# A graph network with sparse FFN: own rows in order, an earlier look-up, another order of stages

### Which function is being tuned?

```python
# x [50000, 256] f32; 25000 edges, sorted by dst; W1..W3 [256, 256]
def _gcn_layer(x, src, dst, norm, W, b, n_nodes):   # src, dst with one self edge per node
    h = x @ W
    msg = h[src] * norm[:, None]                    # norm = deg^-1/2[src] * deg^-1/2[dst]
    return jax.ops.segment_sum(msg, dst, num_segments=n_nodes) + b
...
n = layernorm(x)
x = x + layer3(gelu(layer2(gelu(layer1(n)))))
# FFN on the sequence layernorm(x), 50000 rows: weights = n @ wr; the top k - 1 (k = 25000) rows:
h = gelu(sel @ w1 + b1)                             # [., 1024]
y = (h @ w2 + b2) * w_sel[..., None]
x = x + zeros.at[sel_idx].set(y)
```

### What was edited?

In the first edge pass the targets' own rows no longer come by a second gather from the normalised rows; they are read in order from `x_dst`, which holds the raw input rows, and ScalarE normalises them (`normalise_own`). Their mean and variance are computed by VectorE in the node pass (`statistics_dst`, `aggregate_dst`, `keep_dst`), when POOL has fetched them; the power is taken by POOL at the start of and during the edge pass. `own` and `dst_row` have seven buffers, where they had four; `xe` shares the memory of `eo`; the loops of the edge passes are unrolled by 28 tiles. In the FFN the look-up of a group runs before the scatter of the one before last, one group further ahead of its fetch. In the node pass PE does the three turns ahead of the three products, and the other engines' stages are put in an order that fits.

```diff
+                    at_least(pool, xs_done, k - 6)
...
-                stages = [(turn_rows(0), 3), (multiply(0), 4), (turn_rows(1), 5), (multiply(1), 6), (turn_rows(2), 7),
-                          (multiply(2), 8)]
+                stages = [(turn_rows(0), 3), (turn_rows(1), 5), (turn_rows(2), 7),
+                          (multiply(0), 4), (multiply(1), 6), (multiply(2), 8)]
...
-                stages = [(high(0), 3), (normalise, 2), (gelu(0), 4), (high(1), 5), (gelu(1), 6), (finish, 12), (high(2), 7)]
+                stages = [(high(0), 3), (high(1), 5), (high(2), 7), (normalise, 2), (gelu(0), 4), (finish, 12), (gelu(1), 6)]
...
-                stages = [(residual, 9), (low(0), 3), (statistics, 0), (low(1), 5), (statistics_x2, LN2), (aggregate, 0, LN2),
-                          (low(2), 7), (add_eps, 0, LN2), (scales, 1, LN2), (route, LN2 + 1)]
...
+                def statistics_dst(k):
+
+                    dve.wait_ge(XD_LD[k.at(7)], 32 * (k.turn(7) + 1))
+                    for s in range(2):
+                        last = v_.bn_stats(stats_dst[:, k.at(2), s, :], xd[:, k.at(7), s, :])
+                    last.then_inc(xs_done, 1)
+
+                def aggregate_dst(k):
+
+                    if k.at(U) == 0:
+                        alone(dve, xc_done, k.turn(U))
+                    alone(dve, xs_done, k.n + 1)
+                    for s in range(2):
+                        last = v_.bn_aggr(mv_turn[:, k.at(U), s, :], stats_dst[:, k.at(2), s, :])
+                    last.then_inc(xm_done, 1)
+
+                def keep_dst(k):
+
+                    last = isinstance(k.n, int) and k.n == PAIRS - 1
+                    if k.at(U) == U - 1 or last:
+                        first = k.n - k.at(U)
+                        dve.wait_ge(xm_done, k.n + 1)
+                        v_.tensor_copy(mv_dst_flat[:, bass.ds(first * 4, (k.at(U) + 1) * 4)],
+                                       mv_turn[:, 0:k.at(U) + 1, :, :].rearrange("p k s c -> p (k s c)")).then_inc(xc_done, 1)
+
+                stages = [(residual, 9), (low(0), 3), (low(1), 5), (low(2), 7), (statistics, 0), (statistics_x2, LN2),
+                          (aggregate, 0, LN2), (add_eps, 0, LN2), (scales, 1, LN2), (route, LN2 + 1)]
...
-                turning(dve, HOOK, NP, stages, U)
+                more = [*stages, (statistics_dst, HOOK, PAIRS - NP), (aggregate_dst, HOOK + 1, PAIRS - NP),
+                        (keep_dst, HOOK + 1, PAIRS - NP)]
+                plain(HOOK, HOOK + U, NP, more, U)
+                turning(dve, HOOK + U, HOOK + 3 * U, more, U)
+                plain(HOOK + 3 * U, HOOK + 4 * U, NP, more, U)
+                turning(dve, HOOK + 4 * U, NP, stages, U)
...
+        dst_row = ring("dst_row", [P, 7, P])
         msg = ring("msg", [P, RING, D])
-        own = ring("own", [P, RING, D])
+        own = ring("own", [P, 7, D])
...
-        xe = ring("xe", [P, RING, D])
+        xe = eo
...
-                plain(0, WARM4, ET, stages(layer), RING)
-                turning(eng, WARM4, ET, stages(layer), RING)
-                plain(ET, ET + last, ET, stages(layer), RING)
+                plain(0, U, ET, stages(layer), U)
+                turning(eng, U, ET, stages(layer), U)
+                plain(ET, ET + last, ET, stages(layer), U)
...
-                    at_least(sp, same_done, v.n - RING + 1)
-                    sp.dma_start(dst_row[:, v.at(RING), :],
-                                 turned_dst[v.n].rearrange("(o e) -> o e", o=1).to_broadcast([P, P])).then_inc(DR_LD[v.at(RING)], 16)
+                    at_least(sp, same_done, v.n - 6)
+                    sp.dma_start(dst_row[:, v.at(7), :],
+                                 turned_dst[v.n].rearrange("(o e) -> o e", o=1).to_broadcast([P, P])).then_inc(DR_LD[v.at(7)], 16)
 
                 def load_own(layer):
                     def stage(v):
-                        at_least(sp, tot_done, total(layer, v) - RING + 1)
-                        sp.dma_start(own[:, v.at(RING), :], ext3[layer][v.n]).then_inc(O_LD[v.at(RING)], 16)
+                        at_least(sp, tot_done, total(layer, v) - 6)
+                        sp.dma_start(own[:, v.at(7), :], (ext3[layer] if layer else x_dst3)[v.n]).then_inc(O_LD[v.at(7)], 16)
...
-                    stages = [(load_own(layer) if layer else load_row, 0), (store_tile(layer), 6)]
-                    plain(0, WARM4, ET, stages, RING)
-                    turning(sp, WARM4, ET, stages, RING)
-                    plain(ET, ET + 6, ET, stages, RING)
+                    stages = [*([] if layer else [(load_row, 0)]), (load_own(layer), 0), (store_tile(layer), 6)]
...
-                def fetch_own(t):
-                    at_least(pool, tot_done, t - RING + 1)
-                    g.indirect_dma_start(out=own[:, t % RING, :], out_offset=None, in_=rows[0],
-                                         in_offset=bass.IndirectOffsetOnAxis(ap=dst_safe[:, t:t + 1], axis=0)
-                                         ).then_inc(OG_LD[t % RING], 16)
-
-                for t in range(ET):
+                def power(c):
+                    cols = slice(c * 4, c * 4 + 4)
+                    g.tensor_tensor(rs_d[:, cols], veps_d[:, cols], minus_half[:, 0:4], ALU.pow).then_inc(powd_done, 1)
+
+                def shift(c):
+                    cols = slice(c * 4, c * 4 + 4)
+                    pool.wait_ge(powd_done, c + 1)
+                    g.tensor_tensor(shift_d[:, cols], minus_d[:, cols], rs_d[:, cols], ALU.mult).then_inc(scd_done, 1)
+
+                fetch(0, 0)
+                fetch(0, 1)
+                pool.wait_ge(e_var, 1)
+                for c in range(2):
+                    power(c)
+                    shift(c)
+                for t in range(2, ET):
                     fetch(0, t)
-                    fetch_own(t)
+                    if t % 4 == 2 and t // 4 + 2 < ET // 4:
+                        power(t // 4 + 2)
+                    if t % 4 == 3 and t // 4 + 2 < ET // 4:
+                        shift(t // 4 + 2)
...
+                def normalise_own(v):
+
+                    alone(act, O_LD[v.at(7)], 16 * (v.turn(7) + 1))
+                    alone(act, scd_done, v.turn(4) + 1)
+                    nc.scalar.activation(own[:, v.at(7), :], own[:, v.at(7), :], ACT.Identity,
+                                         bias=shift_d[:, bass.ds(v.n, 1)], scale=rs_d[:, bass.ds(v.n, 1)]).then_inc(on_done, 1)
+
+                visits(act, lambda layer: [*([] if layer else [(normalise_own, 0)]), (high_tile(layer), 1), (gelu_tile(layer), 2)], 2)
...
+                            dve.wait_ge(on_done, n + 1)
                         else:
-                            dve.wait_ge(O_LD[v.at(RING)], 16 * (rounds(layer - 1, v) + 1))
+                            dve.wait_ge(O_LD[v.at(7)], 16 * (v.turn(7) + layer * (ET // 7) + 1))
...
+                look_up(1, 0)
 
                 def turn_body(t):
                     for k in range(2):
-                        look_up(t + 1, k)
                         fetch(t + 1, k)
+                        look_up(t + 1 + k, 1 - k)
```

More of the change, by code:

```diff
@@ L155, in gnn_ffn @@
         wr_row = held("wr_row", [P, D])
+        mv_dst = held("mv_dst", [P, ET, 2])
         bank = [pb(f"bank{i}") for i in range(8)]
@@ L330, in gnn_ffn @@
         xd = ring("xd", [P, 7, 2, D])
+        stats_dst = ring("stats_dst", [P, 2, 2, 6])
+        mv_turn = ring("mv_turn", [P, U, 2, 2])
         n_last = zeros
@@ L360, in gnn_ffn @@
             "n_ld", "n_step", "n_turned", "n_root", "n_ready", "n_st"))
-        n_line = sem("n_line")
+        n_line, xs_done, xm_done, xc_done = (sem(k) for k in ("n_line", "xs_done", "xm_done", "xc_done"))
         rs_flat, shift_flat, dot_flat = (a[:, :, :].rearrange("p n k -> p (n k)") for a in (rs_all, shift_all, dot_all))
+        mv_dst_flat = mv_dst[:, :, :].rearrange("p t c -> p (t c)")
         pT, pM = bank[0:3], bank[3:6]
@@ L872, in gnn_ffn @@
         own_by = ring("own_by", [P, ET])
-        dst_row = ring("dst_row", [P, RING, P])
+        veps_d = ring("veps_d", [P, ET])
+        rs_d = ring("rs_d", [P, ET])
+        minus_d = ring("minus_d", [P, ET])
+        shift_d = ring("shift_d", [P, ET])
+        dst_row = ring("dst_row", [P, 7, P])
         msg = ring("msg", [P, RING, D])
-        own = ring("own", [P, RING, D])
+        own = ring("own", [P, 7, D])
         tot = ring("tot", [P, 2, D])
@@ L894, in gnn_ffn @@
             "fin3_done"))
-        DR_LD, M_LD, O_LD, OG_LD, XE_LD, E_ST, OUT_ST = (sems(k) for k in (
-            "dr_ld", "m_ld", "o_ld", "og_ld", "xe_ld", "e_st", "oute_st"))
+        e_var, powd_done, scd_done, on_done = (sem(k) for k in ("e_var", "powd_done", "scd_done", "on_done"))
+        M_LD, XE_LD, E_ST, OUT_ST = (sems(k) for k in ("m_ld", "xe_ld", "e_st", "oute_st"))
+        DR_LD, O_LD = sems("dr_ld", 7), sems("o_ld", 7)
         pS, pE, pZ = bank[0:2], bank[2:4], bank[4:6]
@@ L902, in gnn_ffn @@
         ROUNDS = ET // RING
-        WARM4 = 12
```

(26 more changed lines are left out.)

### What did one profiled run look like?

How to read it: one execution, slowest core, us unless ns; L and a number is a source line. 1 busy time by engine, 2 the same in 40 slices (tenths; PEclk the granted TensorE clock), 3 DMA queues, 4 the chain that set the end, 5 groups by cost and what they waited for, 6 DMA issues and landing times. The chain is left out here.

```text
span 4251.5 us, 90955 instructions
## 1 busy us (share of the span) xinstructions
PE 3506.1 (82%) x24452; PEld 3175.9 (75%) x24452; DVE 2733.2 (64%) x8454; ACT 2160.2 (51%) x4331; POOL 2760.2 (65%) x2804
## 2 busy tenths in 40 slices
PE   4998999999996666689989882008999999999997
PEld 4998999999995555578877771007888888888886
DVE  4888888888886556567779996654444444444443
ACT  2776777777774333334447662004444444444443
POOL 4885778778787777755557666765555555555555
PEclk9999999999998999999999996558999999999999
DMA  5987888887664666678879886541111111111110
GB/s 102 215 217 222 301 283 299 288 283 245 204 212 129 183 183 184 184 203 248 241 219 271 259 255 184 176 156 41 40 40 40 40 42 41 41 40 41 40 30 12
DMA packets 506326, 684.06 MB, mean 161 GB/s; under 512 B 100643, under 2 KB 330682, under 8 KB 505822
## 3 DMA queue, kind: packets, MB, share of 16 engines
q1 hardware_dynamic: 398834, 480.54, 36.4%
q0 software_dynamic: 102736, 199.29, 17.8%
q10 hardware_dynamic: 4400, 0.05, 0.1%
HBM read 328.59 MB, written 363.29 MB: 163 GB/s over the span
## 5 line engine op out<-in xcount | busy, mean ns | idle before, releaser
L390 PE MATMUL bank<-w_hi,xt_hi 128*128 128x256 f32 x2352 | 659.2, 280 | 0.0
L392 PE MATMUL bank<-w_hi,xt_lo 128*128 128x256 f32 x2352 | 658.7, 280 | 0.1
L391 PE MATMUL bank<-w_lo,xt_hi 128*128 128x256 f32 x2352 | 656.1, 279 | 0.0
L1694 ACT ACTIVATE hid<-bank,fb_col 128x512 f32<-128x512 f32 x416 | 287.4, 691 | 675.0 <-PE bank L1635 430.8
L976 POOL DMA_INDIRECT msg<-rows,got_src x392 | 401.5, 1024 | 273.8 <-PE bank L1012 234.9
L1737 DVE TENSOR_TENSOR hid_lo<-hid,hid_hi 128x512 fp32r<-128x512 f32 x416 | 282.9, 690 | 455.0 <-ACT hid_hi L1698 455.0
L1012 PE MATMUL bank<-msg,same 128*128 128x256 f32 x1176 | 383.5, 408 | 212.1 <-DVE msg L1115 174.3
L1649 PE MATMUL bank<-f_hi,hid_hi 128*128 128x256 f32 x1664 | 478.5, 288 | 54.6 <-DVE hid_lo L1737 54.6
L741 DVE TENSOR_TENSOR xt_lo<-bank,xt_hi 128x512 fp32r<-128x512 f32 x588 | 401.1, 682 | 140.0 <-ACT xt_hi L632 139.5
L1593 POOL DMA_INDIRECT out_dram<-y,put_i x208 | 255.5, 1228 | 346.2 <-DVE y L1749 313.5
L1115 DVE SCALAR_TENSOR_TENSOR msg<-bank,carry_by,msg 128x256 f32<-128x256 f32 x585 | 284.1, 486 | 303.7 <-DMA msg<-rows,src_i 188.8
(11 more groups left out here) (283 smaller groups left out, 10951.6 us busy)
## 6 DMA issues: line engine op xcount, KB each, us to landing
rows<-hid SPq DMA_DIRECT2D x392, 256.0 KB
rows<-n SPq DMA_DIRECT2D x196, 256.0 KB
rows<-eo SPq DMA_DIRECT2D x392, 128.0 KB
own<-rows SPq DMA_DIRECT2D x392, 128.0 KB
xin<-in_x_dram SPq DMA_DIRECT2D x195, 256.0 KB, 3.3
out_dram<-xin SPq DMA_DIRECT2D x195, 256.0 KB, 4.0
x_dst<-xd SPq DMA_DIRECT2D x98, 256.0 KB, 4.5
xe<-x_dst SPq DMA_DIRECT2D x196, 128.0 KB
```

Of the source, the lines that this page charges most:

```text
L390: nc.tensor.matmul(out_ps, hi(k), whi(k), start=False, stop=False, skip_group_check=True)
L391: nc.tensor.matmul(out_ps, hi(k), wlo(k), start=False, stop=False, skip_group_check=True)
L392: last = nc.tensor.matmul(out_ps, lo(k), whi(k), start=False, stop=(k == KC - 1), skip_group_check=True)
L1694: nc.scalar.activation(hid[:, f % 2, :], pA[f % 2][:, :], ACT.Gelu_apprx_tanh, bias=fb1_col[:, f:f + 1]).then_inc(act_done, 1)
```

### What were the times without the change?

| what | value |
|---|---|
| median of 3 runs | 4234.73 us |
| profiled execution, its span | 4253.27 us, 4251.5 us |
| mean granted clock of TensorE | 0.948 |
| busy PE, DVE, ACT, POOL | 82%, 64%, 51%, 65% |
| DMA packets, bytes | 506326, 684.06 MB |

### What did the forecast say?

POOL's two gathers were taken to bound the first edge pass, late rows the FFN, TensorE the node pass. Terms of -127, -90 and +10 us sum to -207 us, 4028 us; predicted 4030 us, range 3980 to 4105 us.

### Did it help?

Change in run time: -3.6%.

The median went from 4234.02 us (4 runs) to 4084.74 us (4 runs, 4068.53 to 4085.61), a ratio of 0.964 with a 95% interval of 0.9612 to 0.9669. The forecast was 4030 us in a range of 3980 to 4105 us, so the time lies inside, but the parts of the sum are each off, by 16 to 57 us.

A forecast was written before the change was run, and what follows sets the result against it.

The forecast's parts named there:

- the waits behind the late rows: FFN: look-up leaves the chain, so VectorE's waits for `ox` go; 2.1 us x 52 groups, 109 us, 90 us counted.
- with one gather per tile less on POOL: First edge pass: second gather leaves POOL, so a tile takes 1.85 us instead of 2.50 us; over 196 tiles -127 us.
- with some waiting: First edge pass: allowance from the next limits, TensorE and DMA at 1.7 us per tile, to the expected 1.85 us.
- VectorE's extra microsecond: Node pass: statistics add about 1 us to VectorE's 5.2 us busy, still under 6.3 us per iteration; +10 us.
- The rival: Node pass: VectorE reaches 7.0 us, costing 70 us, while both other gains fail: 4305 us; chance of slower 0.03.

The follow-up runs named there:

- second execution: The kernel with the full change, unchanged, run once more beside the kernel before: 4070.55 us against 4251.78 us, ratio 0.9576.

### Why was the prediction right or wrong?

The change made the kernel faster by 149 us, from 4234.02 to 4084.74 us (ratio 0.964, 0.9612 to 0.9669); 4030 us had been forecast, with 3980 to 4105 us as the range. **The main cause of the gain is the FFN's earlier look-up.** With only that reordering put into the old kernel it took 4119.14 us against 4240.47 us, -121.3 us. The first edge pass brought the second gain, 70 us in the first profile and 83 us in a second execution, and the node pass took 29 and 26 us back. What of the edge pass's gain belongs to the gather taken off POOL and what to the seven buffers, the shared memory and the longer unrolling was not measured apart; the second and third edge pass got the seven buffers of `own` too, and the second the unrolling, with their gathers unchanged, and they took as long as before (1033.4 and 1033.9 us with the selection).

- *FFN: the waits behind the late rows go, 109 us, of which 90 us counted.* Right in mechanism, too small; the prediction gives no reason for taking 19 us off. The chain was scatter, look-up, fetch, then VectorE's wait for the fetched rows, 5.8 us per group; VectorE stood in that wait, so both kinds of wait on TensorE followed from it, and all vanished together: with the reordering alone TensorE waited for nobody from 3000 us on. The FFN went from 1369.5 to 1240.5 us. The mis-sized term was the idle time of TensorE per group: its two waits on record, 43.7 and 52.5 us over 46 groups, are 2.1 us, while the gain of 129 us over 52 groups is 2.5 us (2.3 us by the 121.3 us of the medians), of 25.9 us from one group's turns to the next before. A product behind a wait is shown longer, 0.39 us instead of 0.28 us, and the next one starts 0.23 us behind it instead of 0.12 us, so some lost time is counted as busy. The Trainium skill says why such a sum can come out short: in "Perfetto Trace Analysis", section "Tensor Engine Instruction (MATMUL, LD_WEIGHTS)", the end of a TensorE instruction is an estimate of the profiler from its size and a delay of SBUF, not an observation. This trace agrees in so far as the idle time counted falls short of the time won; the remaining 0.4 us per group was not taken apart further.

- *First edge pass: with one gather per tile less on POOL, 1.85 us per tile instead of 2.50 us, -127 us.* Right that POOL had been the limit and that TensorE and the DMA engines allow 1.85 us; wrong that nothing else would come before them. It took 431.0 us, or 2.20 us per tile (417.4 us and 2.13 us in the second execution), -70 to -83 us. The step that failed was "with some waiting": a new wait of 106 to 111 us appeared, VectorE for the broadcast row of target numbers, 6.7 us before. SyncE now issues per tile a row load, an own-row load and the store of the tile six back, in program order, and the store waits for ScalarE's result. So the row of tile t + 1 cannot be asked for before the result of tile t - 6 exists, however many buffers are free. The wait for a free row buffer was 0.2 us in all, the wait ahead of the store 90.2 us. With seven buffers kept and only the store moved from six to eight tiles behind, the pass took 356.4 us, 1.82 us per tile, and the kernel 4002.11 us (ratio 0.9435, 0.9419 to 0.9451). The forecast of 1.85 us was thus the time without this wait, and about 61 to 75 us of the expected gain stood in the order of one queue. The kernel before had its row loads and stores in the same order, and SyncE waited 212.7 us ahead of the store; at 2.5 us per tile this held VectorE up for only 6.7 us. Taking the second gather off POOL exposed it.

- *Node pass: VectorE's extra microsecond fits, tightly, +10 us.* It cost 26 to 29 us, in two halves. The forecast added 1 us to 5.2 us of busy time and compared 6.2 us with 6.3 us. With the old order of the stages that is right: VectorE's iteration takes 6.23 us, and the first edge gather comes at 1361.7 us, no later than with the new tiles alone (1363.4 us). The step that failed is that the new order was taken as free: it puts the aggregates and the small operations that depend on them back to back, and VectorE's iteration is 6.52 us, with no wait for another engine in it. The new order without the statistics cost nothing either (1363.3 us); only with both does the gather come at 1373.8 and 1377.2 us. So statistics and new order together cost some 10 to 14 us, about the size forecast but for another reason. The other half, about 13 to 16 us, stood in no term of the sum; it is the place of the tiles alone: the old kernel with the three new tiles merely allocated came to 1363.4 us, against 1347.9 us (and 1350.3 us in the old kernel with the earlier look-up), and was 12.3 us slower than the old kernel beside it.

- *The rival: VectorE keeps its 0.86 us of waits for ScalarE and reaches 7.0 us per iteration.* It did not happen; between 450 and 1100 us VectorE waited 7.3 us in all for `xt_hi`, the high parts that ScalarE makes; before it was 91.6 us. With the old order and the statistics it was 20.0 us from 450 to 1000 us, against 78.6 us in the same stretch of the kernel before: with more work of its own VectorE finds its inputs ready more often, in either order. So the later expectation that going back to the old order would cost 20 to 60 us was wrong too.

The total landed near by luck, because the errors had different signs: FFN 39 us better than counted, first edge pass 44 to 57 us worse, node pass 16 to 19 us worse. These are differences of profiles, and the first pair of them is 169 us apart; the medians are 149 us apart, as the profiled execution of before lay 19 us above its median.

### What carries over to other kernels?

When an engine is relieved, ask of each in-order queue what the next load stands behind: more buffers give no lead if a store that waits for a late result is issued between the loads. Shortening a chain of fetches is worth most where an engine that works in order stands in the chain's last wait, since everything behind it in that engine's program is late as well. For an engine near saturation, compare whole iterations from the timeline, and keep dependent small operations apart by a large one; a sum of busy shares hid 0.3 us of 6.5 us here.

### What did the runs show of the hardware that was not expected?

Moving tiles, without one instruction more, slowed the products of the node pass: 828 starts in the 100 us from 1200 us before and 821 with three unused tiles allocated, at granted clock 1.00, and the mean of the 128x256 product rose from 278 to 280 ns. Every tile allocated behind the first new one moves by 196 x 2 x 4 = 1568 bytes per partition. Which tile's place matters, and why, was not tried. The FFN, whose tiles come from another list, did not change (1240.1 us with the old node pass, 1240.5 us with the new).
